# A post-norm decoder layer on one core: order of the cross attention's engines, and a last stage that shares its sums between TensorE and VectorE

## The chip, the core and the metric

The kernel runs on one core of a Trainium2 chip. The metric is the device time of one execution in microseconds, beside the same kernel before the change. Lower is better.

## What is computed

One decoder layer over 128 sequences of 64 tokens with 128 features, all float32. Self attention with 16 heads, whose scores pass a convolution over the heads, comes first; then the cross attention; then a mixture of eight experts, of which each token uses two. Each of the three ends with a residual and a layer norm without gain or bias:

```python
x = _layernorm(x + _L0_attn_ref(x, ...))
x = _layernorm(x + _L0_xattn_ref(x, ctx_1024, ctx_1024, ...))
x = _layernorm(x + _L0_ffn_ref(x, ...))

def _L0_xattn_ref(query, key, value, Wq, bq, Wk, bk, Wv, bv):
    Q = jnp.einsum('bsd,de->bse', query, Wq) + bq
    K = jnp.einsum('bsd,de->bse', key, Wk) + bk
    V = jnp.einsum('bsd,de->bse', value, Wv) + bv
    scores = jnp.einsum('bqe,bke->bqk', Q, K) * scale
    return jnp.einsum('bqk,bkv->bqv', jax.nn.softmax(scores, axis=-1), V)
```

The mixture takes for each token the two experts with the highest of eight gate scores, computes w2[e] (silu(w1[e] x) * (w3[e] x)) in both, and adds the two results with weights that come from the gate scores.

## The kernel before

The work runs in stages, one after the other: constants, self attention, cross attention, experts, the last stage (`combine`). 8,192 tokens make T = 64 tiles of 128; the cross attention and the last stage take them in 16 units of four tiles (TG = 4). x stays in SBUF in x_all.

**Cross attention** (`cross_attention`). Each engine has its own program, a `body(i, p)` of one iteration, which `skewed` runs for i from 0 to 20: eight iterations written out, then a loop, then the rest. Iteration i holds steps of up to six units: `stage(i, n, UNITS)` names unit i - n, so a unit passes through the iterations in steps 0 to 5. The order of the lines in `body` is the order in which the engine takes its steps; semaphores tie the engines together. A unit w's way:
- step 0: PE transposes x (L931) and the context (L939), ACT copies both to SBUF (L1076, L1079); x was fetched by ACT (`fetch_x1`, L1058) at the end of the iteration before
- step 1: PE makes the products q, k and v (`products`, L945, L948, L954), ACT copies q and k with their biases (L1084, L1087), DVE adds the bias of v (`bias_v`, L1149)
- step 2: PE scores (L967), DVE takes the row maximum off (L1156, L1158), ACT exponent (L1091), DVE `normalise` (L1163 to L1168)
- step 3: PE transposes the probabilities (L976), ACT copies them (L1096), PE multiplies with v (`outputs`, L990), DVE adds the residual and takes the moments (L1175 to L1190), POOL makes rstd and bias of the layer norm (L893, L895), ACT applies them (L1065) and puts x back (L1071)
- step 4: PE transposes the new x (`x2_transposes`, L999), ACT copies it (L1101), PE makes the gate scores (`gate`, L1008), DVE copies them (L1194)
- step 5: DVE picks the two experts and counts (`order_scores` to `count_rows`), PE ranks the tokens of each expert (`ranks`, L1018 to L1024), ACT makes powers and copies the rows (`fill_rows`, L1107), DVE makes weights and destinations (`mixer_weights`, `row_places`), and POOL scatters the rows to DRAM, eight indirect DMAs a unit (L907).

POOL takes in iteration i first rstd and bias of unit i - 3, then the scatters of unit i - 5. PSUM banks are shared, which is what most `need` lines guard.

**Experts** (`experts`). 135 tiles of 128 rows, one expert each. Each tile's results are scattered to the DRAM tensor `results` (L1384), at the place that the row carries. The places are made in `prepare` (`places`, L702): two rows of 512 B per token, in the order of the tokens.

**Last stage** (`combine`). For each unit SP loads both results of its 512 tokens (L1533), PE adds x and the two results by three products with the identity into one PSUM bank (L1544, L1548), DVE takes the moments of the sum (L1588, L1591), POOL makes rstd (L1573, L1576), DVE applies both to the PSUM bank (L1600) and ACT issues the store (L1560). Four buffers and four banks take turns.

Of the kernel before, what the change touches and what calls it, by code (L numbers as in the profile page):

```python
# [626 lines left out]
def prepare(nc, ps, consts, dram):  # L627

    with ExitStack() as ctx:
# [66 lines left out]
        def _(pool):  # L696
# [5 lines left out]
            nc.gpsimd.iota(places[:], pattern=[[TOP * P, T], [1, TOP]], base=0, channel_multiplier=TOP)  # L702
# [43 lines left out]
def cross_attention(nc, ps, consts, dram, x_all, rows, carried, tile_row, tile_weights):  # L746
# [11 lines left out]
    with ExitStack() as ctx:  # L758
# [164 lines left out]
        def _(pe):  # L923
# [18 lines left out]
            def products(u, p):  # L942
                pe.wait_ge(x1T_sb, u + 1)
                need(pe, q_sb, u)
                nc.tensor.matmul(ps_q, consts["xwq"][:], x1T[p][:], start=True, stop=True).then_inc(q_mm, 1)  # L945
                pe.wait_ge(cT_sb, u + 1)
# [80 lines left out]
            def body(i, p):  # L1027
                if (w := stage(i, 2, UNITS)) is not None:
                    scores(w, p)
                if (u := stage(i, 0, UNITS)) is not None:  # L1030
# [10 lines left out]
                if (w := stage(i, 3, UNITS)) is not None:  # L1041
                    outputs(w, 1 - p)
                if (w := stage(i, 4, UNITS)) is not None:
                    gate(w)
                if (w := stage(i, 5, UNITS)) is not None:
                    ranks(w)
# [7 lines left out]
        def _(act):  # L1054
# [18 lines left out]
            def copy_xT(u, p):  # L1073
                act.wait_ge(xt_mm, u + 1)
                need(act, q_mm, u - 1)
                nc.scalar.copy(x1T[p][:], ps_xt).then_inc(x1T_sb, 1)  # L1076
                act.wait_ge(ct_mm, u + 1)
# [36 lines left out]
            def body(i, p):  # L1114
                if (u := stage(i, 0, UNITS)) is not None:
                    copy_xT(u, p)
                if (w := stage(i, 2, UNITS)) is not None:
                    exponent(w, p)
                if (w := stage(i, 3, UNITS)) is not None:
# [8 lines left out]
                if (u := stage(i, -1, UNITS)) is not None:  # L1128
                    fetch_x1(u, 1 - p)
                if (w := stage(i, 3, UNITS)) is not None:  # L1130
                    layernorm_apply(w, 1 - p)
                    keep_x2(w, 1 - p)

# [4 lines left out]
        def _(dve):  # L1138
# [118 lines left out]
            def body(i, p):  # L1257
# [7 lines left out]
                if (u := stage(i, 1, UNITS)) is not None:  # L1265
                    bias_v(u, 1 - p)
# [3 lines left out]
                if (w := stage(i, 3, UNITS)) is not None:  # L1270
# [3 lines left out]
                if (w := stage(i, 3, UNITS)) is not None:  # L1274
                    moments_out(w, 1 - p)
                if (w := stage(i, 2, UNITS)) is not None:
                    normalise(w, p)
# [220 lines left out]
def combine(nc, ps, consts, results, x_all, out):  # L1498
# [3 lines left out]
    LAG, START = 2, 8  # L1502
    with ExitStack() as ctx:  # L1503
# [3 lines left out]
        def sem(name):  # L1507
            return ctx.enter_context(nc.semaphore("c2_" + name))

        parts = [tile(f"parts{p}", [P, TG, TOP, D]) for p in range(4)]  # L1510
        done = [tile(f"done{p}", [P, TG, D]) for p in range(4)]
        stats = [tile(f"stats{p}", [P, TG, 6]) for p in range(2)]
        mv = [tile(f"mv{p}", [P, TG, 2]) for p in range(2)]
        veps = [tile(f"veps{p}", [P, TG]) for p in range(2)]
        rstd = [tile(f"rstd{p}", [P, TG]) for p in range(2)]
        landed = [sem(f"landed{p}") for p in range(4)]
        stored = [sem(f"stored{p}") for p in range(4)]
        sum_mm, mv_done, veps_done, rstd_done, out_done = (
            sem(n) for n in ("sum_mm", "mv", "veps", "rstd", "out"))
        part_tiles = results.rearrange("(t p n) e -> p t (n e)", p=P, n=TOP)  # L1520
# [8 lines left out]
        def _(sp):  # L1529
            def body(i, p):  # L1530
                if (u := stage(i, 0, UNITS)) is not None:
                    need(sp, sum_mm, u - 3)
# [6 lines left out]
        def _(pe):  # L1539
            def body(i, p):  # L1540
                if (u := stage(i, 0, UNITS)) is not None:

                    need(pe, out_done, u - 3)
# [3 lines left out]
                    for n in range(TOP):  # L1547
# [114 lines left out]
```

## Time and profile before

| | us |
|---|---|
| runs: median (lowest to highest of 3) | 1210.86 (1210.39 to 1213.65) |
| the profiled execution's own time | 1213.57 |
| its span, first to last instruction | 1211.8 |
| busy: PE, DVE, ACT, POOL | 1041.6, 844.0, 718.7, 583.6 |
| cross attention, first fetch to last scatter issued | 513.85 to 764.4 |
| last stage, first load issued to end of span | 1158.0 to 1211.8 |

Busy times count what an engine executes, not what it waits for; a stage's limit is read from its own stretch. PE's matmuls overlap, so the start of one and the start of the next tell more than a single duration. A row of the timeline merges equal instructions that follow each other ("x4"); the time in brackets is how long the engine stood idle before it, and the releaser is what ended that.

### The profile page before, as it was taken

The numbers are of one execution on the slowest core, as the hardware profiler recorded it, in microseconds if no ns is written. First come the engines' busy times: TensorE is split into PE (matmuls) and PEld (weight loads), VectorE is DVE, ScalarE is ACT, GpSimd is POOL, SyncE is SP. The second block draws the span as 40 slices with busy tenths as digits, with TensorE's granted clock in tenths as the row PEclk, the third lists the DMA queues.
The fourth block names the chain that finished last, engine by engine and source line by source line (L and its number), as shares of the span: only waits on it lengthen the run. The fifth ranks groups of instructions, "written<-read, shape, count | busy, mean of one in ns | idle before, by whom it ended". The sixth has DMA issues, their size and how long they took to land. (4 is left out here: it accounts for less than half of the span.)

```text
span 1211.8 us, 29519 instructions
## 1 busy us (share of the span) xinstructions
PE 1041.6 (86%) x9255; PEld 774.0 (64%) x9255; DVE 844.0 (70%) x2225; ACT 718.7 (59%) x1335; POOL 583.6 (48%) x801
## 2 busy tenths in 40 slices
PE   2699999999999999676776751599999999999977
PEld 1355555555555555445554530599999999999923
DVE  1789899989999999327666666266666666666548
ACT  1688888888888888355654541355555555555400
POOL 1555555555555554103776677344444444444424
PEclk9899999999999999787777765699999999999979
DMA  3101010101010100021211112111111111111167
GB/s 73 36 10 37 10 36 9 35 9 35 9 35 9 35 0 1 2 61 36 67 62 59 36 46 63 44 50 47 48 46 46 47 47 46 45 48 46 36 191 225
DMA packets 76950, 55.09 MB, mean 45 GB/s; under 512 B 11206, under 2 KB 71760, under 8 KB 76896
## 3 DMA queue, kind: packets, MB, share of 16 engines
q1 hardware_dynamic: 56704, 33.13, 9.9%
q0 software_dynamic: 8416, 16.93, 4.2%
q10 hardware_dynamic: 11776, 4.36, 1.3%
q8 instruction: 27, 0.44, 0.2%
q14 instruction: 27, 0.22, 0.1%
HBM read 32.68 MB, written 22.16 MB: 45 GB/s over the span
## 5 line engine op out<-in xcount | busy, mean ns | idle before, releaser
L539 DVE SCALAR_TENSOR_TENSOR near<-ps,c_cw,near 128x512 f32<-128x512 f32 x256 | 177.2, 742 | 28.8 <-ACT near L445 28.8
L1477 DVE TENSOR_TENSOR f_hidden<-ps,f_silu 128x512 f32<-128x512 f32 x135 | 93.4, 692 | 131.5 <-ACT f_silu L1452 113.5
L1384 POOL DMA_INDIRECT results<-f_y,f_place x135 | 134.8, 998 | 33.8 <-POOL f_gate L1382 20.0
L305 PE MATMUL ps<-near,qT 128*64 128x512 f32 x512 | 138.0, 617 | 10.0 <-DVE near L547 10.0
L907 POOL DMA_INDIRECT rows<-row,to x128 | 125.5, 980 | 43.1 <-issue 42.8
L1408 PE MATMUL ps<-f_xT,f_w 128*128 128x128 f32 x1080 | 144.4, 277 | 0.0
L1413 PE MATMUL ps<-f_xT,f_w 128*128 128x128 f32 x1080 | 143.8, 276 | 0.0
L1422 PE MATMUL ps<-f_w,f_hidden 128*128 128x128 f32 x1080 | 142.7, 275 | 0.0
L1447 ACT COPY f_w<-w_all 128x512 f32 x135 | 83.6, 619 | 97.1 <-PE ps L1422 95.3
L199 POOL TENSOR_TENSOR near<-kpad,c_cw 128x1024 f32<-128x1024 f32 x64 | 121.7, 1923 | 35.7 <-ACT kpad L426 35.7
L1408 PEld LDWEIGHTS ps<-f_xT,f_w 128*128 128x128 f32 x1080 | 133.1, 194 | 0.0
L1413 PEld LDWEIGHTS ps<-f_xT,f_w 128*128 128x128 f32 x1080 | 132.6, 193 | 0.0
L1422 PEld LDWEIGHTS ps<-f_w,f_hidden 128*128 128x128 f32 x1080 | 131.2, 192 | 0.1
L1382 POOL TENSOR_TENSOR f_gate<-f_nought 1x1 f32<-1x1 f32 x135 | 24.7, 183 | 192.6 <-DVE f_y L1484 192.5
L1470 DVE COPY f_w<-w_all 128x1024 f32 x135 | 94.1, 697 | 32.1 <-issue 29.2
L305 PE MATMUL ps<-far,qT 128*64 128x384 f32 x512 | 105.1, 489 | 0.0
L445 ACT ACTIVATE near<-kpad,c_cwb,c_cw 128x512 f32<-128x512 f32 x128 | 97.4, 809 | 2.3
L1452 ACT ACTIVATE f_silu<-ps 128x512 f32<-128x512 f32 x135 | 80.6, 597 | 24.9 <-PE ps L1408 23.1
L463 ACT COPY probsT<-ps 128x512 f32<-128x512 f32 x128 | 74.3, 581 | 34.1 <-PE ps L317 34.0
L458 ACT ACTIVATE probs<-probs 128x1024 f32<-128x1024 f32 x64 | 67.4, 1053 | 33.6 <-DVE probs L561 32.8
L555 DVE TENSOR_REDUCE top<-ps 128x16 f32<-128x1024 f32 x64 | 77.6, 1213 | 13.8 <-PE ps L305 13.8
L328 PEld LDWEIGHTS ps<-vbd,probsT 128*64 128x64 f32 x2048 | 71.8, 140 | 22.9 <-issue 20.1
(203 smaller groups left out, 1920.8 us busy)
## 6 DMA issues: line engine op xcount, KB each, us to landing
f_row<-rows SPq DMA_DIRECT2D x135, 65.0 KB, 1.8
c_parts<-results SPq DMA_DIRECT2D x16, 512.0 KB, 4.7
staged<-in_L_ffn_w SPq DMA_DIRECT2D x24, 256.0 KB, 4.1
x_in<-in_x SPq DMA_DIRECT2D x16, 256.0 KB, 2.9
ctx_in<-in_ctx SPq DMA_DIRECT2D x16, 256.0 KB, 2.9
out<-c_done ACTq DMA_DIRECT2D x16, 256.0 KB, 4.1
results<-f_y,f_place POOLq DMA_INDIRECT x135, 2.3
rows<-row,to POOLq DMA_INDIRECT x128, 2.3
```

Of the source, the lines that this page charges most:

```text
L199: return nc.gpsimd.tensor_tensor(to[half][:, :, j:j + 2, :], kpad[p][:, :, t:t + S].unsqueeze(2).to_broadcast([P, NB, 2, S]), consts["cw"] ...
L305: last = nc.tensor.matmul(ps_s[s][64 * b:64 * b + 64, 0:columns], qT[p][:, (BT * s + b) * S:(BT * s + b + 1) * S], keys[half][:, BT * s + ...
L445: nc.scalar.activation(near[half][:, :, j, :], kpad[p][:, :, 0:S], ACT.Identity, bias=consts["cwb"][:, o:o + 1], scale=consts["cw"][:, o, ...
L539: nc.vector.scalar_tensor_tensor(out=near[half][:, :, j, :], in0=ps_k, scalar=consts["cw"][:, o, 1:2], in1=near[half][:, :, j, :], op0=ALU ...
L907: pool.indirect_dma_start(rows, bass.IndirectOffsetOnAxis(to[p][:, t, n:n + 1], 0), row[p][:, t, n, :], None).then_inc(scattered[p], 16)
L1384: pool.indirect_dma_start(results, bass.IndirectOffsetOnAxis(place[s][:, 0:1], 0), y[s][:], None, bounds_check=last_place, oob_is_err=Fals ...
L1408: last = nc.tensor.matmul(ps_1[p][:, cols], w13[p][:, 0, cols], xT[p][:], start=True, stop=True)
L1413: last = nc.tensor.matmul(ps_3[p][:, cols], w13[p][:, 1, cols], xT[p][:], start=True, stop=True)
L1422: last = nc.tensor.matmul(ps_y[p], hidden[p][:, cols], w2[p][:, cols], start=(f == 0), stop=(f == FC - 1))
L1447: nc.scalar.copy(w2[p][:], w_all[:, bass.ds(at + 2 * F, F)]).then_inc(w2_copied, 1)
L1470: nc.vector.tensor_copy(w13[p][:].rearrange("p m f -> p (m f)"), w_all[:, bass.ds(at, 2 * F)]).then_inc(w13_copied, 1)
L1477: nc.vector.tensor_tensor(hidden[p][:], ps_3[p], silu[p][:], ALU.mult).then_inc(hidden_done, 1)
```

## The change

In the cross attention only the order within `body` changes, on PE, ACT and DVE; what the steps do stays. `products` and `copy_xT` are each cut in two so that their halves can stand apart. In `prepare` the places are numbered by partition first, so that the two results of a partition's 64 tokens lie in one run of DRAM; a unit's load then reads 4 KB in one piece for each partition, where it read four pieces of 1 KB. In the last stage PE adds x and the first result, DVE adds the second from SBUF and keeps the sum in SBUF (`res`), takes the moments there, POOL makes rstd and bias, and ACT applies them; the store is issued one iteration later.

The diff, cut; in the three `body` functions the `if` line that guards each step is left out. The places, in `prepare`:

```diff
-            nc.gpsimd.iota(places[:], pattern=[[TOP * P, T], [1, TOP]], base=0, channel_multiplier=TOP)
+            nc.gpsimd.iota(places[:], pattern=[[TOP, T], [1, TOP]], base=0, channel_multiplier=TOP * T)
```

The cross attention's PE:

```diff
             def body(i, p):
                     scores(w, p)
+                    p_transposes(w, 1 - p)
                     x_transposes(u, p)
                     ctx_transposes(u, p)
-                    p_transposes(w, 1 - p)
+                    outputs_ready(w)
-                    products(u, 1 - p)
+                    q_products(u, 1 - p)
-                    outputs_ready(w)
+                    outputs(w, 1 - p)
+                    ranks(w)
+                    kv_products(u, 1 - p)
                     x2_transposes(w, p)
-                    outputs(w, 1 - p)
                     gate(w)
-                    ranks(w)
```

Its ACT:

```diff
             def body(i, p):
+                    copy_pT(w)
+                    exponent(w, p)
                     copy_xT(u, p)
-                    exponent(w, p)
-                    copy_pT(w)
+                    copy_cT(u, p)
+                    powers_of_gap(w)
                     copy_qk(u, 1 - p)
-                    powers_of_gap(w)
                     fill_rows(w, 1 - p)
                     copy_x2T(w)
-                    fetch_x1(u, 1 - p)
                     layernorm_apply(w, 1 - p)
                     keep_x2(w, 1 - p)
+                    fetch_x1(u, 1 - p)
```

Its DVE:

```diff
                     near_scores(w)
                     count_rows(w)
-                    bias_v(u, 1 - p)
+                    layernorm_stats(w, 1 - p)
+                    moments_out(w, 1 - p)
                     mixer_weights(w, 1 - p)
                     row_places(w, 1 - p)
-                    layernorm_stats(w, 1 - p)
+                    bias_v(u, 1 - p)
+                    normalise(w, p)
                     copy_gate(w)
-                    moments_out(w, 1 - p)
-                    normalise(w, p)
```

The last stage, in the order constants, loads, PE, ACT, POOL, DVE; what is removed besides is the old application on DVE and POOL's step for eps:

```diff
-    LAG, START = 2, 8
+    LAG, START = 3, 8
-        part_tiles = results.rearrange("(t p n) e -> p t (n e)", p=P, n=TOP)
+        part_tiles = results.rearrange("(p t n) e -> p t (n e)", p=P, n=TOP)
...
-                    for n in range(TOP):
-                        last = nc.tensor.matmul(ps_sum[p], consts["ident"][:], parts[p][:, :, n, :],
-                                                start=False, stop=(n == TOP - 1))
-                    last.then_inc(sum_mm, 1)
+                    nc.tensor.matmul(ps_sum[p], consts["ident"][:], parts[p][:, :, 0, :],
+                                     start=False, stop=True).then_inc(sum_mm, 1)
...
+            def apply(w, s):
+                q = s % 2
+                act.wait_ge(bias_done, w + 1)
+                need(act, stored[s], 4 * (w - s))
+                for t in range(TG):
+                    last = nc.scalar.activation(done[s][:, t, :], res[s][:, t, :], ACT.Identity,
+                                                bias=bias[q][:, t:t + 1], scale=rstd[q][:, t:t + 1])
+                last.then_inc(out_done, 1)
...
+                    nc.gpsimd.tensor_tensor(rstd[q][:], veps[q][:], consts["mhalf"][:], ALU.pow)
+                    pool.drain()
+                    nc.gpsimd.tensor_tensor(bias[q][:], minus[q][:], rstd[q][:], ALU.mult).then_inc(bias_done, 1)
...
+                need(dve, out_done, w - 3)
+                nc.vector.tensor_tensor(res[s][:], ps_sum[s].rearrange("p (t e) -> p t e", t=TG),
+                                        parts[s][:, :, 1, :], ALU.add).then_inc(res_done, 1)
+                dve.wait_ge(res_done, w + 1)
+                for t in range(TG):
+                    nc.vector.bn_stats(stats[:, t, :], res[s][:, t, :])
+                dve.drain()
+                for t in range(TG):
+                    nc.vector.bn_aggr(mv[:, t, :], stats[:, t, :])
+                dve.drain()
+                need(dve, bias_done, w - 1)
+                nc.vector.tensor_scalar(veps[q][:], mv[:, :, 1], EPS, None, ALU.add)
+                nc.vector.tensor_scalar(minus[q][:], mv[:, :, 0], -1.0, None, ALU.mult).then_inc(veps_done, 1)
```

How the order of the instructions changes, at two places. First PE in one full iteration of the cross attention, before, from the scores (xkT, xqT) to the gate scores (c_gateT); the ranks follow:

```order
L967 MATMUL ps<-xkT,xqT 64x64 x8
L931 MATMUL ps<-c_ident,x_1 128x128 x4
L939 MATMUL ps<-c_ident,ctx_in 128x128 x4
L976 MATMUL ps<-c_ident,xweights 128x128 x2
L945 MATMUL ps<-x1T,c_xwq 128x512
L948 MATMUL ps<-ctxT,c_xwk 128x512
L954 MATMUL ps<-c_xwv,ctxT 64x128 x8
L999 MATMUL ps<-c_ident,x_1 128x128 x4
L990 MATMUL ps<-xv,xprobsT 64x128 x8
L1008 MATMUL ps<-c_gateT,x2T 128x8 x4
```

and now, from the scores to k's product; v, the second layer's transposes (L1001) and the gate scores follow:

```order
L969 MATMUL ps<-xkT,xqT 64x64 x8
L978 MATMUL ps<-c_ident,xweights 128x128 x2
L931 MATMUL ps<-c_ident,x_1 128x128 x4
L939 MATMUL ps<-c_ident,ctx_in 128x128 x4
L945 MATMUL ps<-x1T,c_xwq 128x512
L992 MATMUL ps<-xv,xprobsT 64x128 x8
L1020 MATMUL ps<-carried_b,c_ones_b 128x32
L1023 MATMUL ps<-both_b,c_ones_b 128x24
L1023 MATMUL ps<-both_b,c_ones_b 128x16
L1023 MATMUL ps<-both_b,c_ones_b 128x8
L1026 MATMUL ps<-both_b,c_below_b 128x32
L950 MATMUL ps<-ctxT,c_xwk 128x512
```

The transposes of the probabilities (xweights) and the output products (xv, xprobsT) stand ahead of k and v now, the ranks (both_b) too, and the second layer's transposes come last.

Second DVE in the same stage, before, from bias_v (xv) past mixer weights and row places to the moments:

```order
L1149 TENSOR_TENSOR xv<-ps,c_xbv 128x512
L1237 TENSOR_TENSOR kept<-powers,near 128x64
L1239 TENSOR_REDUCE power_sum<-kept 128x8
L1242 RECIPROCAL row<-power_sum 128x8
L1243 COPY row<-c_tokens 128x8
L1248 TENSOR_TENSOR picked<-chosen,ps 128x64
L1250 TENSOR_SCALAR region<-placef 128x8
L1252 TENSOR_REDUCE offset<-picked 128x8
L1255 TENSOR_TENSOR to<-region,offset 128x8
L1175 TENSOR_TENSOR xres<-ps,x_all 128x512
L1180 BN_STATS xstats<-xres 128x6 x4
L1184 BN_AGGR xmv<-xstats 128x2 x4
```

and now, from the residual (xres) on; the last of the row places, bias_v, normalise and the gate copy follow:

```order
L1182 TENSOR_TENSOR xres<-ps,x_all 128x512
L1187 BN_STATS xstats<-xres 128x6 x4
L1191 BN_AGGR xmv<-xstats 128x2 x4
L1196 TENSOR_SCALAR xveps<-xmv 128x4
L1197 TENSOR_SCALAR xminus<-xmv 128x4
L1244 TENSOR_TENSOR kept<-powers,near 128x64
L1246 TENSOR_REDUCE power_sum<-kept 128x8
L1249 RECIPROCAL row<-power_sum 128x8
L1250 COPY row<-c_tokens 128x8
L1255 TENSOR_TENSOR picked<-chosen,ps 128x64
L1257 TENSOR_SCALAR region<-placef 128x8
L1259 TENSOR_REDUCE offset<-picked 128x8
```

Residual and moments stand ahead of mixer weights and row places now, and no bias_v is between them and the counting of the rows.

## Rows read from the trace of the kernel before

**Rows 1.** Windows by stage: length, busy PE, PEld, DVE, ACT, POOL, clock, DMA, GB/s.

```profile
562.00:706.00 144.00, 103.81 (x866) 73.62 (x863) 94.93 (x540) 77.68 (x172) 100.81 (x122) 0.76 0.18 56
767.00:1153.00 386.00, 380.23 (x3375) 379.61 (x3375) 231.03 (x540) 201.28 (x406) 159.04 (x271) 0.99 0.17 45
1158.00:1212.00 54.00, 44.88 (x96) 19.12 (x96) 39.99 (x192) 0.00 (x0) 19.31 (x32) 0.88 0.76 233
```

**Rows 2.** Who waited for whom, cross attention: us in total, times, longest us.

```profile
ACT x L1065 <- POOL xbias L895: 91.3, 16, 7.6
POOL xrstd L893 <- DVE xminus L1190: 57.1, 14, 25.1
```

**Rows 3.** Timeline of POOL, cross attention: start us, us, line, [idle before <-releaser].

```profile
561.25 1.01 POOL L893 TENSOR_TENSOR xrstd<-xveps,c_mhalf 128x4 f32<-128x4 f32 x1 [11.16 <-DVE xminus L1190]
...
562.50 0.18 POOL L904 TENSOR_TENSOR xgate<-xnought 1x1 f32<-1x1 f32 x1
...
613.67 0.20 POOL L895 TENSOR_TENSOR xbias<-xminus,xrstd 128x4 f32<-128x4 f32 x1
...
705.40 1.04 POOL L893 TENSOR_TENSOR xrstd<-xveps,c_mhalf 128x4 f32<-128x4 f32 x1 [0.39 <-DVE xminus L1190]
...
717.29 1.04 POOL L893 TENSOR_TENSOR xrstd<-xveps,c_mhalf 128x4 f32<-128x4 f32 x1
...
729.20 1.04 POOL L893 TENSOR_TENSOR xrstd<-xveps,c_mhalf 128x4 f32<-128x4 f32 x1
```

**Rows 4.** Timeline of DVE, one iteration of the cross attention.

```profile
607.25 0.69 DVE L1149 TENSOR_TENSOR xv<-ps,c_xbv 128x512 f32<-128x512 f32 x1 [2.50 <-PE ps L990]
607.85 0.22 DVE L1237 TENSOR_TENSOR kept<-powers,near 128x64 f32<-128x64 f32 x1
...
610.06 0.69 DVE L1175 TENSOR_TENSOR xres<-ps,x_all 128x512 f32<-128x512 f32 x1
...
612.29 0.41 DVE L1163 TENSOR_REDUCE xtotal<-xprobs 128x4 f32<-128x256 f32 x1
...
613.50 0.37 DVE L1200 MAX8 ordered<-gates 128x8 f32<-128x8 f32 x4
...
617.48 0.17 DVE L1233 TENSOR_TENSOR carried<-carried,unit_sum 128x8 f32<-128x8 f32 x1
```

**Rows 5.** Timeline of ACT, the same stretch.

```profile
613.90 1.65 ACT L1065 ACTIVATE x<-xres,xbias,xrstd 128x128 f32<-128x128 f32 x4 [5.50 <-POOL xbias L895]
...
616.20 0.58 ACT L1076 COPY x1T<-ps 128x512 f32<-128x512 f32 x1
...
620.53 0.66 ACT L1058 COPY x<-x_all 128x512 f32 x1
```

**Rows 6.** Timeline of PE, the same stretch.

```profile
612.24 1.12 PE L967 MATMUL ps<-xkT,xqT 128*64 128x64 f32 x16 [3.11 <-DVE gates L1194]
613.30 1.12 PE L931 MATMUL ps<-c_ident,x 128*128 128x128 f32 x4
...
615.06 0.63 PE L976 MATMUL ps<-c_ident,xweights 128*128 128x128 f32 x2
...
619.65 0.67 PE L990 MATMUL ps<-xv,xprobsT 64*64 64x128 f32 x16
```

**Rows 7.** Timeline of PE, last stage.

```profile
1162.00 3.78 PE L1548 MATMUL ps<-c_parts,c_ident 128*128 128x512 f32 x4 [1.88 <-DMA c_parts<-results]
...
1168.63 1.02 PE L1544 MATMUL ps<-x_all,c_ident 128*128 128x512 f32 x2
...
1202.10 1.02 PE L1544 MATMUL ps<-x_all,c_ident 128*128 x2
```

**Rows 8.** Timeline of DVE, last stage, its last instructions.

```profile
1206.14 2.85 DVE L1600 TENSOR_SCALAR c_done<-ps,c_mv,c_rstd 128x128 f32<-128x128 f32 x8
```

**Rows 9.** DMA queues, 1156 to 1212 us: packets, MB, share of 16 engines.

```profile
q1 hardware_dynamic: 8448, 8.39, 48.9%
q10 hardware_dynamic: 8448, 4.20, 24.6%
```

More of the change, by code:

```diff
@@ L940, in ctx_transposes, with q_products @@
                 last.then_inc(ct_mm, 1)
-            def products(u, p):
+            def q_products(u, p):
                 pe.wait_ge(x1T_sb, u + 1)
@@ L1029, in body @@
                     scores(w, p)
+                if (w := stage(i, 3, UNITS)) is not None:
+                    p_transposes(w, 1 - p)
                 if (u := stage(i, 0, UNITS)) is not None:
@@ L1076, in copy_xT, with copy_cT @@
                 nc.scalar.copy(x1T[p][:], ps_xt).then_inc(x1T_sb, 1)
+            def copy_cT(u, p):
                 act.wait_ge(ct_mm, u + 1)
@@ L1114, in body @@
             def body(i, p):
+                if (w := stage(i, 3, UNITS)) is not None:
+                    copy_pT(w)
+                if (w := stage(i, 2, UNITS)) is not None:
+                    exponent(w, p)
                 if (u := stage(i, 0, UNITS)) is not None:
                     copy_xT(u, p)
-                if (w := stage(i, 2, UNITS)) is not None:
-                    exponent(w, p)
-                if (w := stage(i, 3, UNITS)) is not None:
-                    copy_pT(w)
+                    copy_cT(u, p)
+                if (w := stage(i, 5, UNITS)) is not None:
+                    powers_of_gap(w)
                 if (u := stage(i, 1, UNITS)) is not None:
@@ L1127, in body @@
                     copy_x2T(w)
-                if (u := stage(i, -1, UNITS)) is not None:
-                    fetch_x1(u, 1 - p)
                 if (w := stage(i, 3, UNITS)) is not None:
@@ L1132, in body @@
                     keep_x2(w, 1 - p)
+                if (u := stage(i, -1, UNITS)) is not None:
+                    fetch_x1(u, 1 - p)
             fetch_x1(0, 0)
@@ L1264, in body @@
                     count_rows(w)
-                if (u := stage(i, 1, UNITS)) is not None:
-                    bias_v(u, 1 - p)
+                if (w := stage(i, 3, UNITS)) is not None:
+                    layernorm_stats(w, 1 - p)
+                    moments_out(w, 1 - p)
                 if (w := stage(i, 5, UNITS)) is not None:
@@ L1510, in combine @@
         parts = [tile(f"parts{p}", [P, TG, TOP, D]) for p in range(4)]
+        res = [tile(f"res{p}", [P, TG, D]) for p in range(4)]
         done = [tile(f"done{p}", [P, TG, D]) for p in range(4)]
-        stats = [tile(f"stats{p}", [P, TG, 6]) for p in range(2)]
-        mv = [tile(f"mv{p}", [P, TG, 2]) for p in range(2)]
+        stats = tile("stats", [P, TG, 6])
+        mv = tile("mv", [P, TG, 2])
         veps = [tile(f"veps{p}", [P, TG]) for p in range(2)]
+        minus = [tile(f"minus{p}", [P, TG]) for p in range(2)]
         rstd = [tile(f"rstd{p}", [P, TG]) for p in range(2)]
+        bias = [tile(f"bias{p}", [P, TG]) for p in range(2)]
         landed = [sem(f"landed{p}") for p in range(4)]
         stored = [sem(f"stored{p}") for p in range(4)]
-        sum_mm, mv_done, veps_done, rstd_done, out_done = (
-            sem(n) for n in ("sum_mm", "mv", "veps", "rstd", "out"))
-        part_tiles = results.rearrange("(t p n) e -> p t (n e)", p=P, n=TOP)
+        sum_mm, res_done, veps_done, bias_done, out_done = (
+            sem(n) for n in ("sum_mm", "res", "veps", "bias", "out"))
+        part_tiles = results.rearrange("(p t n) e -> p t (n e)", p=P, n=TOP)
         out_tiles = out.rearrange("(t b) s e -> (b s) t e", b=BT)
@@ L1555, in _, with store @@
         def _(act):
+            def apply(w, s):
[6 more added lines that the diff above has]
+                last.then_inc(out_done, 1)
+            def store(z, s):
+                act.wait_ge(out_done, z + 1)
+                act.dma_start(out_tiles[:, bass.ds(TG * z, TG), :], done[s][:]).then_inc(stored[s], 16)
             def body(i, p):
-                if (z := stage(i, 2, UNITS)) is not None:
-                    s = (p - 2) % 4
-                    act.wait_ge(out_done, z + 1)
-                    act.dma_start(out_tiles[:, bass.ds(TG * z, TG), :], done[s][:]).then_inc(stored[s], 16)
+                if (w := stage(i, 2, UNITS)) is not None:
+                    apply(w, (p - 2) % 4)
+                if (z := stage(i, 3, UNITS)) is not None:
+                    store(z, (p - 3) % 4)
             run(act, body)
@@ L1606, in body @@
                     moments(w, (p - 1) % 4)
-                if (z := stage(i, 2, UNITS)) is not None:
-                    apply(z, (p - 2) % 4)
             run(dve, body)
```

33 lines of the change are left out of this document (7 added, 26 removed).

## The prediction

> **What bounds the kernel now.** I read the stages by windows first, then who waited for whom in the two stages that the change touches, then the timelines of single engines there. The profiled execution took 1213.57 us (span 1211.8), the median of the runs is 1210.86: the sums below are differences, made against the profiled execution and then taken off the median, which lies 2.7 us lower.
>
> In the cross attention PE is busy for 103.8 of 144 us and POOL for 100.8 [rows 1]: no engine is full. The list of waits shows a ring that is closed through POOL: ACT waits for POOL's bias (91.3 us in all), POOL waits for DVE's moments (57.1 us) [rows 2]. POOL's timeline prices it. One iteration's POOL work is rstd, bias and eight scatters. Where POOL didn't have to wait, at the end of the stage, one rstd followed the other after 729.20 - 717.29 = 11.91 us. From 561.25 to 705.40 us eleven periods took 144.15 us, 13.10 each [rows 3]. So **POOL's own work is the floor, and about 1.2 us per iteration is waiting above it**. The reader should see in DVE's timeline why the moments come late: the engine stands 2.5 us in front of bias_v (waiting for PE's output products), then does the mixer weights and row places, and only then residual and moments [rows 4]. On PE the output products stand behind the products of k and v and the second layer's transposes, and start 7.4 us after the scores; before these PE waited 3.1 us for DVE's copy of the gate scores [rows 6].
>
> In the last stage PE paces: from 1168.63 to 1202.10 us its 13 periods took 33.47 us, 2.575 each, with no gap between, for three f32 products against the identity, two instructions each [rows 7].
>
> **The cross attention, step by step.** Outputs and moments move ahead. The new rings, from rows at the clock that they had:
>
> Ring over POOL. From bias done: ACT's four applications and the copy into x_all, 616.20 - 613.90 = 2.30, the fetch of x1 that now stands behind them, 0.66 [rows 5]; PE's transposes of x and context, 615.06 - 613.30 = 1.76; the q product, 0.86 to 1.9 (a pair of such instructions: a third of 2.575 at the full clock, half of the 3.78 of four at the low one [rows 7]); outputs 0.67 [rows 6]; DVE from residual to the end of the moments, 612.29 - 610.06 = 2.23, with a 0.12 copy that goes elsewhere [rows 4]. That is 8.4 to 9.5 us. POOL is back from its scatters only at 11.91 - 1.3 = 10.6 us after that bias. So the moments are there first, and POOL doesn't wait.
>
> Ring between DVE and PE. Scores 1.06, probability transposes 0.63, x and context 1.76, q 0.86 to 1.9, outputs 0.67 [rows 6, 7]; moments 2.23, mixer and places 610.06 - 607.85 = 2.21 at most (0.35 of it waiting for ranks), bias_v 607.85 - 607.25 = 0.60, normalise 613.50 - 612.29 = 1.21 [rows 4]: 11.2 to 12.3 us. This one is close to POOL's 11.91. It takes scores, x and context at the low clock, as the rows have them: the granted clock of this stretch was 0.76 [rows 1], so both levels, 1.2 and 2.4 GHz, occur in it. I take a period of 12.0 us, between the floor and the slow end of this ring: 144.15 - 11 x 12.0 = **12.1 us less**. Bounds: 13.1 at the floor; 10 if every period is 12.2.
>
> The moves that cost nothing: x1's fetch behind the application is in the first ring, and is what PE's transposes then wait for; the probability transposes ahead of x delay PE only while x1 isn't there anyway. The ranks, now ahead of k and v, wait for DVE's count; that ends in row 617.48 [rows 4], 4.2 us after the ordering began, and outputs come later than that. Row filling must be through before the scatters start, 12 us after the bias before; outputs end 6.2 to 7.3 us after it (the first ring less the moments), and between them lie only the ranks, k's product and its copy. If k and v were late, the second layer's copy and the application behind it on ACT would be late next.
>
> The way into the stage: the first scatter now starts at 562.50 us, behind moments that were DVE's last step of that iteration [rows 3]. With moments first, bias_v (0.60) and POOL's rstd and bias (1.04 + 0.20 and a gap, 1.3) leave the chain up to it, and outputs come earlier by k, v and the second layer's transposes, less the 0.66 fetch and the earlier probability transposes. I take **2.0 us less**, bounds 0 and 4: an earlier row of the same iteration isn't there to compare. After 705.40 us POOL doesn't wait now [rows 3], so nothing is gained there.
>
> **The expert stage.** Its arithmetic and order stay. Only the destinations of its 135 result scatters change: a partition's rows of results lie together (64 tiles x 2 x 512 B = 64 KB) and the next partition's 64 KB further. I cost that at nothing: PE is busy for 380 of the 386 us of this stage [rows 1], and a scatter has eight tiles of buffer before anyone waits for it.
>
> **The last stage.** PE drops one of three products: 2.575 x 2/3 = 1.72 per unit. DVE gets residual, statistics and two small steps, the same forms as residual to moments in the cross attention, 2.23 [rows 4], and loses the application. ACT gets four applications, 1.65 [rows 5], and keeps the issue of the store. POOL has rstd, a drain and the bias, the 1.3 from above and somewhat more. So DVE becomes the pace, 2.23. First parts were used at 1162.00 us, and four instructions took 3.78 us there, at the low clock [rows 7]: two take 1.9, so the first sum is ready at 1163.9. The second needs four more: six after 1162.00, four at 3.78 and two at the 0.66 that all ten up to 1168.63 took on average [rows 7], at 1167.1. From there 15 units x 2.23 end at 1200.6 us; POOL 1.3, ACT 1.65, and from the last application to the end of the span the 2.8 us that it takes now (1211.8 - 1208.99 [rows 8]): 1206.4, with some 0.2 of semaphores 1206.6. That is **5.2 us less**. Its cover is the transfers: reads took 48.9% and writes 24.6% of the 16 engines in a window of 56 us [rows 9], 27.4 and 13.8 us of all engines, 1.71 and 0.86 per unit, together 2.57. But four units are loaded ahead, the reads come in pieces four times as long, and if nothing got faster in them the last unit would still have landed by 1158 + 2 + 27.4 + 11 x 0.86 = 1197, before DVE reaches it (1198.4). Bounds: 0.2 less, if transfers pace every unit with 2.57; 7 less, if both the first two sums come as fast as the later ones.
>
> **Sum:** 12.1 + 2.0 + 5.2 = 19.3 us less: 1213.57 becomes 1194.3, and against the median 1210.86 - 19.3 is **1191.5** (1191.56). A measurement of this kernel can tell about 0.3%, 3.6 us.
>
> **The rivals.**
> 1. *The ring between DVE and PE binds instead of POOL.* For it: 11.2 to 12.3 us by rows of which some stand at the low clock; with every PE step low it reaches 13. Against it: DVE's wait in front of bias_v and PE's wait for the gate copy, the idle time that would be used up, are 2.5 and 3.1 us per iteration [rows 4, 6]. The stage then keeps its 13.1 us period and only the last stage gains, 1205.7. Chance 0.12.
> 2. *Transfers pace the last stage.* For it: 1.71 + 0.86 is just today's period [rows 9]. Against it: PE has no gap that a late transfer would leave [rows 7]. 14.1 + 0.2 less: 1196.6. Chance 0.08. That the 4 KB pieces are not made (the address pattern stays cut in 1 KB) ends here or changes nothing, since DVE paces.
> 3. *PE at 1.2 GHz in the last stage.* PE would be busy for 1.72 of 2.23 us, and idle time is what came before every low stretch here; at the low clock four instructions take 3.78 [rows 7] and PE paces: 1163.9 + 15 x 3.78 = 1220.6, then 2.2 + 1.3 + 1.65 + 2.8: 1228.6, 16.8 more; with 14.1 less, 1213.6. Against it: the gaps of 0.5 us are a sixth of the 3.1 us that stood before the slow scores of rows 6. Chance 0.04.
> 4. *Slower: the new spacing of results slows the reads.* All 128 partitions read 4 KB each at steps of 64 KB, a power of two. If reads took twice as long per byte, 54.8 us, the transfers would pace: 1158 + 2 + 54.8 + 9 of stores between = 1223.8, then 2.2 + 1.3 + 1.65 + 2.8 = 1231.8, 20 us more; with 14.1 less, 1216.8. It decides from 1.8 times on: below that the cross attention's gain outweighs it. No row shows steps of 64 KB; the nearest, steps of 1 KB, ran at these 27.4 us. Chance 0.04.
>
> The Trainium skill has a rule that speaks against the change here ("DMA: Bandwidth & Descriptors", section "Latency and other measured facts"): rows at large power-of-two pitches in HBM copy slower, 207 GB/s at 512 KiB against 214 when padded, and 103 at 4 MiB. It gives nothing at 64 KiB; by its value for 512 KiB the reads would take 3% longer and the sum would stay, by that for 4 MiB it would be rival 4. No run here shows it yet.
>
> **How the numbers follow.** Forecast 0.72, rivals 0.12, 0.08, 0.04, 0.04. The forecast's own range is 1186.8 (13.1 + 4 + 7 less) to 1200.7 (10 + 0 + 0.2 less). With rival 2 it holds 0.80; the tails of the forecast and the unknown clock take it to 1185 and 1203. Faster by over 0.3%: forecast, rivals 1 and 2, 0.92. Within 0.3%: rival 3, 0.04. Slower: rival 4, 0.04.
>
> **What would show it.** Right: POOL's rstd follow each other by 11.9 to 12.2 us from the first scatter on, and its wait for the moments falls from 57.1 us by some 15; DVE's wait for PE before bias_v is gone; the first scatter starts near 560.5 us; in the last stage DVE's residuals follow by 2.2 to 2.3 us and PE has gaps. Wrong: POOL still waits for DVE in each iteration (rival 1); DVE waits for sums, and PE for transfers (rival 2, 4) or PE's instructions take 0.9 us each to the end (rival 3).

## The result, and the profile after

The changed kernel took 1195.78 us (median of 4 runs, 1194.72 to 1196.79), the kernel before 1212.26 (4 runs). The ratio of the two is put at 0.9869, with a 95% interval of 0.9855 to 0.9883: about 15.9 us less. (The quotient of the two medians alone would be 0.9864, 16.5 us; below, kernels are compared by their ratios to the kernel before.) The profiled execution took 1194.72 us, its span is 1193.0. The forecast was 19.3 us less (1191.5, range 1185 to 1203): right in direction and range, and too large by 3.4 us. The mechanism of both parts held; the size of the last stage's part didn't.

The changed kernel by windows, for the stages of [rows 1] (same columns):

```profile
560.00:704.00 144.00, 107.96 (x922) 73.12 (x921) 108.00 (x614) 86.69 (x185) 111.05 (x133) 0.77 0.19 60
752.00:1138.00 386.00, 379.81 (x3375) 379.19 (x3375) 231.03 (x540) 201.30 (x406) 159.37 (x271) 0.99 0.17 45
1142.70:1193.00 50.30, 33.36 (x64) 12.25 (x64) 34.32 (x176) 26.35 (x64) 19.32 (x32) 0.84 0.78 251
```

All four engines do more in the same 144 us of the cross attention. The expert stage is untouched. The last stage takes 50.3 us from its first load, where it took 53.8, and DVE, not PE, is the busiest in it (34.3 us against 33.4).

Its waits in the cross attention, beside [rows 2]:

```profile
POOL xrstd L893 <- DVE xminus L1197: 42.0, 3, 22.6
ACT x L1068 <- POOL xbias L895: 35.4, 15, 6.3
DVE xres L1182 <- PE ps L992: 33.8, 14, 6.2
```

and POOL's timeline, beside [rows 3]:

```profile
558.35 1.01 POOL L893 TENSOR_TENSOR xrstd<-xveps,c_mhalf 128x4 f32<-128x4 f32 x1 [10.12 <-DVE xminus L1197]
...
559.91 0.18 POOL L904 TENSOR_TENSOR xgate<-xnought 1x1 f32<-1x1 f32 x1 [0.28 <-DVE to L1262]
570.82 1.14 POOL L893 TENSOR_TENSOR xrstd<-xveps,c_mhalf 128x4 f32<-128x4 f32 x1
...
607.85 0.20 POOL L895 TENSOR_TENSOR xbias<-xminus,xrstd 128x4 f32<-128x4 f32 x1
...
617.69 0.95 POOL L907 DMA_INDIRECT rows<-row,to  x1 [0.30 <-issue]
...
690.59 1.04 POOL L893 TENSOR_TENSOR xrstd<-xveps,c_mhalf 128x4 f32<-128x4 f32 x1
...
714.40 1.05 POOL L893 TENSOR_TENSOR xrstd<-xveps,c_mhalf 128x4 f32<-128x4 f32 x1
```

POOL waited for the moments 14 times before; now it does so three times, all while the pipeline fills. From 570.82 to 714.40 twelve periods took 143.58 us, 11.97 each, without a wait for the moments. What is late next is on DVE: it stands idle for the outputs, 2.4 us per iteration on average, which costs nothing as long as POOL is full. DVE in one such iteration, beside [rows 4]:

```profile
615.73 0.69 DVE L1182 TENSOR_TENSOR xres<-ps,x_all 128x512 f32<-128x512 f32 x1 [2.80 <-PE ps L992]
...
617.90 0.16 DVE L1197 TENSOR_SCALAR xminus<-xmv 128x4 f32<-128x4 f32 x1
...
619.63 0.69 DVE L1156 TENSOR_TENSOR xv<-ps,c_xbv 128x512 f32<-128x512 f32 x1
```

and PE, beside [rows 6]:

```profile
608.61 1.12 PE L969 MATMUL ps<-xkT,xqT 128*64 128x64 f32 x16 [1.47 <-DVE gates L1201]
...
611.12 1.11 PE L931 MATMUL ps<-c_ident,x 128*128 128x128 f32 x4 [0.77 <-ACT x L1061]
...
612.88 1.92 PE L945 MATMUL ps<-x1T,c_xwq 128*128 128x512 f32 x2
614.72 0.71 PE L992 MATMUL ps<-xv,xprobsT 64*64 64x128 f32 x16
```

The moments end at 618.06 us, POOL's last scatter of the unit before at 618.64: 0.6 us of slack. The outputs start 6.1 us after the scores, where it was 7.4.

In the last stage, DVE's timeline (the units' residuals, and inside two units the rows around the gaps):

```profile
1148.43 0.69 DVE L1606 TENSOR_TENSOR c_res<-ps,c_parts 128x512 f32<-128x512 f32 x1 [12.30 <-PE ps L1557]
...
1151.39 0.69 DVE L1606 TENSOR_TENSOR c_res<-ps,c_parts 128x512 f32<-128x512 f32 x1 [0.58 <-PE ps L1557]
...
1162.14 0.38 DVE L1613 BATCH_NORM_AGGREGATE c_mv<-c_stats 128x2 f32<-128x6 f32 x4
1162.59 0.17 DVE L1616 TENSOR_SCALAR c_veps<-c_mv 128x4 f32<-128x4 f32 x1
1162.67 0.16 DVE L1617 TENSOR_SCALAR c_minus<-c_mv 128x4 f32<-128x4 f32 x1
1162.74 0.69 DVE L1606 TENSOR_TENSOR c_res<-ps,c_parts 128x512 f32<-128x512 f32 x1
...
1164.94 0.16 DVE L1617 TENSOR_SCALAR c_minus<-c_mv 128x4 f32<-128x4 f32 x1
1165.20 0.69 DVE L1606 TENSOR_TENSOR c_res<-ps,c_parts 128x512 f32<-128x512 f32 x1
...
1166.87 0.38 DVE L1613 BATCH_NORM_AGGREGATE c_mv<-c_stats 128x2 f32<-128x6 f32 x4
1167.40 0.17 DVE L1616 TENSOR_SCALAR c_veps<-c_mv 128x4 f32<-128x4 f32 x1
...
1184.67 0.69 DVE L1606 TENSOR_TENSOR c_res<-ps,c_parts 128x512 f32<-128x512 f32 x1
```

Up to 1162.74 us five periods took 11.35, 2.27 each; from there nine took 21.93, 2.44 each. The extra time stands in small gaps: ahead of the residual 0.26 us between the starts instead of 0.07, ahead of veps 0.53 instead of 0.45. At first I put this down to the transfers, since PE's weight loads wait 15.5 us for the reads. The experiments say otherwise, and the rows did already. PE and DVE around one such read:

```profile
1169.88 1.13 PE L1557 MATMUL ps<-c_parts,c_ident 128*128 128x512 f32 x2 [0.98 <-DMA c_parts<-results]
...
1172.38 0.69 DVE L1606 TENSOR_TENSOR c_res<-ps,c_parts 128x512 f32<-128x512 f32 x1
```

PE waits for the read, but its sum is ready 1.4 us before DVE takes it; the other sums from the first slow unit on are ready 1.7 to 2.7 us ahead.

### The profile page after: what moved, and what is told of

It reads as the page before. It is cut to its first block and busy times, and to the rows that moved or that the text cites. A ratio compares the mean times of both kernels' runs of the same rounds, so it can differ in the third digit from the quotient of the medians.

```text
span 1193.0 us, 29540 instructions
## 1 busy us (share of the span) xinstructions
PE 1029.4 (86%) x9223; PEld 761.0 (64%) x9223; DVE 839.5 (70%) x2209; ACT 749.9 (63%) x1399; POOL 585.1 (49%) x801
## 5 line engine op out<-in xcount | busy, mean ns | idle before, releaser
L1388 POOL TENSOR_TENSOR f_gate<-f_nought 1x1 f32<-1x1 f32 x135 | 24.7, 183 | 192.1 <-DVE f_y L1490 192.0
L458 ACT ACTIVATE probs<-probs 128x1024 f32<-128x1024 f32 x64 | 67.4, 1054 | 33.4 <-DVE probs L561 32.5
L1448 ACT COPY f_xT<-ps 128x128 f32<-128x128 f32 x135 | 35.8, 265 | 81.6 <-PE ps L1406 81.6
```

## The experiments

**The two parts apart.** `cross_only` takes the whole last stage and the places from the kernel before; `last_only` takes only these from the changed one.

> The new order in the cross attention alone; places and last stage as before. Theory (the parts add up, and the cross attention has nearly all of the gain): in the two profiles the stretch up to the experts shortened by 13.9 us when 0.95 us, by which everything before the stage lay earlier, is taken off; so about 13.5 to 14 us less than before, a ratio near 0.9886, POOL's rstd 11.9 to 12.0 us apart. Rival (the gains depend on one another, or the earlier start of the experts is given back later): under 10 us less, above 0.992.

> The new numbering of places and the new last stage alone; the cross attention keeps its old order. Theory (parts add up): the last stage ran 50.3 us from its first load to the end of the span where it ran 53.8, and the experts 0.5 us less: 3.5 to 4 us less than before, ratio near 0.997; DVE's residuals 2.27 us apart in the first units, about 2.44 later. Rival (my forecast's size, DVE paces throughout): 5.2 us less, 0.9957. Rival (64 KB spacing makes the experts' scatters slower and the stage's gain is lost): 0 or slower.

Measured: 0.9901 (0.9886 to 0.9916), 12.0 us less, and 0.9971 (0.9959 to 0.9983), 3.5 us less. They add up to 15.5 of 15.9, so within the intervals the parts are independent. The last stage is as its profile says. The cross attention is worth 12.0 (10.2 to 13.8 by the interval), where the two profiles showed 13.9. A second execution of the old order suggests why; POOL in `last_only`:

```profile
561.26 1.01 POOL L893 TENSOR_TENSOR xrstd<-xveps,c_mhalf 128x4 f32<-128x4 f32 x1 [11.83 <-DVE xminus L1190]
...
703.63 1.04 POOL L893 TENSOR_TENSOR xrstd<-xveps,c_mhalf 128x4 f32<-128x4 f32 x1 [0.48 <-DVE xminus L1190]
```

Here the eleven periods took 142.37 us, not 144.15 [rows 3]: the waits vary from execution to execution. The full engine varied less: eleven periods took 132.2 us in the changed kernel, and up to 133.1 (in `cross_only`) in the five other profiled executions whose cross attention is the same.

**Is POOL the period?** One idle power on POOL behind each unit's scatters, in the changed kernel and in the one before:

```diff
+        spare = tile("t_spare", [P, TG])
...
-                need(pool, opened, w)
+                need(pool, opened, 2 * w)
...
                                                 row[p][:, t, n, :], None).then_inc(scattered[p], 16)
+                nc.gpsimd.tensor_tensor(spare[:], consts["eps"][:, 0:TG], consts["mhalf"][:, 0:TG],
+                                        ALU.pow).then_inc(opened, 1)
```

> The changed kernel with one idle power of 128x4 more on POOL behind each unit's scatters (1.04 us a piece, result unused). Theory (POOL's own work is the period of the cross attention): 15 periods longer by 1.04 to 1.1, 15 to 17 us more than the changed kernel, so about the time of the kernel before. Rival (the ring DVE-PE sets the 12.0 us, POOL has slack): under 5 us more.

> The same idle power on POOL in the kernel before. Theory (there POOL waits 1.2 us per iteration for DVE's moments, so the added 1.04 disappears in that wait until about 705 us, and counts only in the last four or five units, in which POOL didn't wait): 4 to 6 us more than before. Rival (POOL is the period there too): 15 us more.

Measured: 0.9983 (0.9973 to 0.9993), 13.8 us more than the changed kernel, and 1.0035 (1.0026 to 1.0045), 4.2 us more than the kernel before. The first is a little short of the 15 to 17 us that I expected, the second is within its 4 to 6. POOL in the changed kernel with the added power:

```profile
570.60 1.00 POOL L894 TENSOR_TENSOR xrstd<-xveps,c_mhalf 128x4 f32<-128x4 f32 x1
...
726.42 1.00 POOL L894 TENSOR_TENSOR xrstd<-xveps,c_mhalf 128x4 f32<-128x4 f32 x1
```

Twelve periods of 12.99, against 11.97: the added power counts in every one. In the kernel before it counts only at the end; POOL there:

```profile
561.52 1.01 POOL L894 TENSOR_TENSOR xrstd<-xveps,c_mhalf 128x4 f32<-128x4 f32 x1 [11.17 <-DVE xminus L1193]
...
706.63 1.00 POOL L894 TENSOR_TENSOR xrstd<-xveps,c_mhalf 128x4 f32<-128x4 f32 x1
...
719.51 1.00 POOL L894 TENSOR_TENSOR xrstd<-xveps,c_mhalf 128x4 f32<-128x4 f32 x1
```

Eleven periods of 13.19 (13.10 without it), then one of 12.88 where it was 11.91. So POOL was not the bound before and is now.

The other way, POOL's power becomes a product, L893:

```diff
-                nc.gpsimd.tensor_tensor(rstd[p][:], veps[p][:], consts["mhalf"][:, 0:TG], ALU.pow)...
+                nc.gpsimd.tensor_tensor(rstd[p][:], veps[p][:], consts["mhalf"][:, 0:TG], ALU.mult)...
```

> The changed kernel, but in the cross attention POOL's power is a product of the same shape (its square root is left out, so the normalised values and with them the choice of experts differ); only the cross attention's period is read. A product of this shape takes POOL 0.20 us where the power takes 1.04, so its own work falls from 11.91 to 11.07 us. Theory (POOL is the bound, and the ring DVE-PE comes next at about 11.2, the 11.97 of the changed kernel less the 0.77 us that PE still waits for x in each iteration): periods of 11.1 to 11.4 us, 8 to 11 us less up to the experts. Rival (the ring DVE-PE was the bound all along): periods stay at 12.0.

Measured: 0.9772 (0.9752 to 0.9792), 11.8 us less than the changed kernel; the experts' part of that is not to be compared, since other experts are chosen. POOL:

```profile
568.66 0.21 POOL L893 TENSOR_TENSOR xrstd<-xveps,c_mhalf 128x4 f32<-128x4 f32 x1
...
705.30 0.21 POOL L893 TENSOR_TENSOR xrstd<-xveps,c_mhalf 128x4 f32<-128x4 f32 x1
```

Twelve periods of 11.39: below POOL's 11.97, above the 11.07 that POOL would now need; the last power starts 9.1 us earlier than in the changed kernel, within the 8 to 11 expected. The next bound is at 11.4. POOL now waits for DVE's places (4.1 us in these twelve periods), which fits the ring DVE-PE (11.2 to 12.3 in the forecast, 11.2 by PE's slack); that this ring is the next bound was not tried by itself.

**Which engine's order matters?** `dve_old`: DVE's `body` as before, PE's and ACT's as changed.

```diff
-                    layernorm_stats(w, 1 - p)
-                    moments_out(w, 1 - p)
+                    bias_v(u, 1 - p)
                     mixer_weights(w, 1 - p)
                     row_places(w, 1 - p)
-                    bias_v(u, 1 - p)
-                    normalise(w, p)
+                    layernorm_stats(w, 1 - p)
                     copy_gate(w)
+                    moments_out(w, 1 - p)
+                    normalise(w, p)
```

> The changed kernel with DVE's steps of the cross attention in the old order (the moments behind the v bias, mixer weights and row places); PE and ACT keep the new one. Theory (the moments must follow the outputs at once): the v bias now waits for v's products, which stand behind outputs, ranks and k on PE, so the moments end some 5 us later after the bias of the layer norm than the 10.0 us that the changed kernel takes, and the period becomes 14 to 16.5 us: 30 to 60 us slower than the changed kernel, slower than before too. Rival (PE's order alone brings the gain): within 3 us of the changed kernel.

Measured: 1.0292 (1.0274 to 1.0310), 35 us slower than before, 51 slower than the changed kernel; POOL's periods are 16.0 us (176.24 for eleven), as expected. Two of its waits, 560 to 745 us:

```profile
DVE xv L1156 <- PE ps L956: 73.2, 12, 7.0
POOL xrstd L893 <- DVE xminus L1197: 58.7, 12, 14.1
```

PE's and ACT's new order without DVE's is worse than none: PE puts v last, and a DVE that still wants v first waits some 6 us for it with the moments queued behind. So the gain needs DVE's list to agree with PE's. PE's and ACT's lists were not undone singly; what DVE's new list is worth without them is open.

**What paces the last stage?** First the transfers: `old_places` numbers the places as before (1 KB pieces again), `half_stores` stores two tiles of four.

```diff
-                act.dma_start(out_tiles[:, bass.ds(TG * z, TG), :], done[s][:]).then_inc(stored[s], 16)
+                act.dma_start(out_tiles[:, bass.ds(TG * z, TG // 2), :], done[s][:, 0:TG // 2, :]).then_inc(stored[s], 16)
```

> The changed kernel with the old numbering of places, so the reads come in pieces of 1 KB again; the arithmetic of the last stage stays new. Theory (the 16 DMA engines pace the second half, and reads cost 27.4 us of all engines in 1 KB pieces against 25.5 in 4 KB pieces): later units 1.71 + 0.86 = 2.57 us apart instead of 2.44, the first sum 0.3 us later, the last stage 1.5 to 2 us longer than in the changed kernel. Rival (DVE sets the pace, the pieces don't matter): no difference that the profile shows in the pitch. Rival (the 64 KB spacing costs something): the last stage gets shorter.

> The changed kernel, but the last stage stores only two of each unit's four tiles; half of the output is left unwritten. Theory (reads and writes together fill the DMA engines in the second half): 0.43 us per unit of writes less, so DVE paces with 2.27 us to the end, nine units lose 0.17 each: 1.5 us less in the last stage, with the shorter last store up to 2. PE's waits for the loads, 15.5 us on the weight side in the changed kernel, nearly vanish. Rival (four buffers and the landing time of a read pace it, not the engines' load): the later units stay 2.4 us apart.

Measured: 0.9888 (0.9873 to 0.9903) and 0.9876 (0.9861 to 0.9891); neither can be told from the changed kernel. My theory fell in both. DVE in `half_stores`:

```profile
1165.36 0.68 DVE L1606 TENSOR_TENSOR c_res<-ps,c_parts 128x512 f32<-128x512 f32 x1
...
1167.81 0.69 DVE L1606 TENSOR_TENSOR c_res<-ps,c_parts 128x512 f32<-128x512 f32 x1
...
1187.28 0.69 DVE L1606 TENSOR_TENSOR c_res<-ps,c_parts 128x512 f32<-128x512 f32 x1
```

The nine later periods take 21.92 us, against 21.93; in `old_places` from 1164.44 to 1186.35 us 21.91. Single periods agree too (2.45, 2.43, 2.42, 2.33, then 2.67). With half of the writes the time that the reads took changed (27.3 us of all engines, against 25.5), the periods didn't; that speaks for the program and not the transfers. The slower periods begin with unit 7 (counted from 0), the first that DVE takes inside its loop over registers, and 2.67 is where the loop turns. `unrolled` writes all units out:

```diff
-            skewed(engine, UNITS, LAG, START, body, turn=4)
+            for i in range(UNITS + LAG):
+                body(i, i % 4)
```

> The changed kernel with the last stage's sixteen units written out, without the loop over registers (units 7 to 14 on DVE ran in the loop). Theory: with half of the writes, and with 1 KB pieces, the later residuals stayed exactly as far apart (2.46, 2.43, 2.42, 2.33, 2.67 us, repeating by four), and DVE's extra time stands in gaps ahead of two of its instructions, so the loop's own register work on DVE costs 0.17 per unit, not the transfers: all residuals 2.27 apart, 9 x 0.17 = 1.5 us less than the changed kernel. Rival (transfers pace after all, 25.5 + 13.7 us of all engines in 16 units): the later pitch stays near 2.44. Rival (the longer program has to be fetched): a unit here and there waits, and no gain is left.

Measured: 0.9861 (0.9843 to 0.9878), 1.0 us less than the changed kernel, within both intervals. The rows settle it; DVE in `unrolled`:

```profile
1152.70 0.69 DVE L1607 TENSOR_TENSOR c_res<-ps,c_parts 128x512 f32<-128x512 f32 x1 [0.52 <-PE ps L1558]
...
1184.47 0.68 DVE L1607 TENSOR_TENSOR c_res<-ps,c_parts 128x512 f32<-128x512 f32 x1
```

Fourteen periods of 2.27, no slower half; from first load (1143.92 us) to the end 49.2 us instead of 50.3, 1.1 of the 1.5 us expected.

**Going on from there.** `bias_dve` moves the layer norm's bias from POOL to DVE, behind the mixer weights; `last_pool` is `unrolled` with the two small steps on POOL (and without the drain that stood ahead of them on DVE); `both` joins them.

```diff
-                nc.gpsimd.tensor_tensor(bias[p][:], minus[p][:], rstd[p][:], ALU.mult).then_inc(bias_done, 1)
...
+            def norm_bias(w, p):
+                dve.wait_ge(rstd_done, w + 1)
+                nc.vector.tensor_tensor(bias[p][:], minus[p][:], rstd[p][:], ALU.mult).then_inc(bias_done, 1)
```

```diff
+                    nc.gpsimd.tensor_tensor(veps[q][:], mv[q][:, :, 1], consts["eps"][:], ALU.add)
+                    nc.gpsimd.tensor_tensor(minus[q][:], nought[:], mv[q][:, :, 0], ALU.subtract)
...
-                nc.vector.tensor_scalar(veps[q][:], mv[:, :, 1], EPS, None, ALU.add)
-                nc.vector.tensor_scalar(minus[q][:], mv[:, :, 0], -1.0, None, ALU.mult).then_inc(veps_done, 1)
```

> The changed kernel with the layer norm's bias of the cross attention made on DVE, behind the mixer weights, instead of on POOL. POOL's own work falls by that instruction and its gap, about 0.3 us, to 11.6. Theory (POOL is the bound, other rings lie below 11.6): periods of 11.6 to 11.7 us, 13 x 0.33 = 4 us less than the changed kernel. Rival (DVE's ring grows by the added instruction and the wait for the root, and binds): periods of 12 or more, no gain.

> The changed kernel with the last stage written out, and with its two small steps (variance plus eps, mean times minus one) on POOL instead of DVE. Theory (DVE is the pace): residuals 2.05 to 2.12 us apart instead of 2.27, 15 x 0.15 to 0.2 = 2.3 to 3 us less than with the written-out stage alone; POOL's longer chain gives 0.4 back once at the end. Rival (the transfers are just behind DVE: 39.2 us of all engines for 16 units, 2.45 a unit): DVE waits for sums in the second half and under 1 us is gained.

> Both of these together: if the parts add up, 4 us in the cross attention, 1 by the written-out loop and 2 by the small steps, 7 us less than the changed kernel, ratio to the kernel before near 0.981. If the rings of the cross attention bind at 12.0, about 3 us less, 0.9845.

Measured: 0.9946 (0.9930 to 0.9962), 0.9847 (0.9829 to 0.9864) and 0.9914 (0.9896 to 0.9932). `bias_dve` is 9.3 us slower than the changed kernel, its periods are 12.74 us (twelve from 571.37 to 724.28). Its waits, 560 to 706 us:

```profile
PE ps L967 <- DVE gates L1203: 32.4, 12, 3.9
...
POOL xgate L902 <- DVE to L1264: 13.3, 12, 1.1
DVE xbias L1199 <- POOL xrstd L893: 13.3, 11, 2.4
```

DVE now stands 1.2 us per iteration for the root, and behind it in DVE's queue are the places, the v bias, the weights and the gate copy that PE's scores wait for. The ring DVE-PE had 0.6 us to spare, if it is what `pool_less` showed at 11.39, and was handed 1.4: 11.39 + 1.2 + 0.16 (the instruction) is 12.75. The rival of that expectation came; my theory priced the instruction and took the wait as nearly nothing. `both` missed both of its numbers for the same reason: the loss of 9.3 us and the gain of `last_pool`, 2.7, make 0.9924, and 0.9914 was measured.

`last_pool` is the fastest of the kernels that leave nothing out, 1193.40 us, though its interval overlaps that of the changed kernel. From the first load (1145.64 us) its last stage takes 46.6 us, 2.6 less than in `unrolled`; 2.3 to 3 was expected. DVE's residuals in it, with two rows of PE:

```profile
1154.23 0.69 DVE L1613 TENSOR_TENSOR c_res<-ps,c_parts 128x512 f32<-128x512 f32 x1 [0.76 <-PE ps L1559]
...
1165.87 0.66 DVE L1613 TENSOR_TENSOR c_res<-ps,c_parts 128x512 f32<-128x512 f32 x1
...
1172.91 1.12 PE L1559 MATMUL ps<-c_parts,c_ident 128*128 128x512 f32 x2 [0.72 <-DMA c_parts<-results]
...
1174.07 0.69 DVE L1613 TENSOR_TENSOR c_res<-ps,c_parts 128x512 f32<-128x512 f32 x1
...
1174.91 1.12 PE L1559 MATMUL ps<-c_parts,c_ident 128*128 128x512 f32 x2
...
1176.07 0.69 DVE L1613 TENSOR_TENSOR c_res<-ps,c_parts 128x512 f32<-128x512 f32 x1
...
1182.30 0.66 DVE L1613 TENSOR_TENSOR c_res<-ps,c_parts 128x512 f32<-128x512 f32 x1
```

Six periods of 1.94, then eight of 2.05: in the second half ACT waits for earlier stores to leave its buffers, a wait that the changed kernel doesn't have:

```profile
ACT c_done L1571 <- DMA out<-c_done: 5.0, 7, 1.0
```

The stores are not all: the residuals at 1174.07 and 1176.07 start 0.04 us after their sums, the first of which PE began 0.72 us late, when its read had landed. So transfers, stores and reads, seem to be the bound behind DVE, at about 2.05 us per unit; that is read from these rows, and neither was tried by itself.

## Why the prediction was right, and where not

**Cross attention, steady part: right.** Eleven periods of 12.02 us against the 12.0 forecast, POOL without waits for the moments, shown by the added and the removed power. The ring over POOL came out at 10.0 us (bias done 608.05, moments 618.06), above my 8.4 to 9.5: from the outputs' start to the residual it took 1.0 us instead of 0.67, and the moments took 2.3. It stayed under POOL's 10.6, so it cost nothing. Rival 1 (DVE and PE bind) is refuted, but by 0.6 us only.

**The way in: 2.0 forecast, 0.8 to 2.0 measured.** The step that opens the first scatter (L904) starts at 559.91 instead of 562.50 us, and 0.94 of that lay ahead of the stage (the self attention's last layer norm begins on POOL at 509.22 us, where it was 510.16). That leaves 1.65; in `cross_only`, with that step at 561.45, it is 1.1. By POOL's power just ahead of it, from which the eleven periods are counted, it is 1.96 here (558.35 instead of 561.25, less 0.94) and 0.8 to 1.6 in the five other executions of the new order.

**Experts: right.** 380 us of PE in 386, as before.

**Last stage: the term "15 units x 2.23" was mis-sized.** Fourteen of those periods took 33.28 us instead of 31.2, 2.1 more: 0.04 each because DVE's own chain is 2.27, and 0.17 in each of nine for the loop's register work. The second sum came 0.4 us earlier than worked out. Together 1.7 of the 5.2 us are missing, as measured (3.5). Rival 2 (transfers at 2.57) did not come, though by the time alone its 1196.6 us lies nearer to the 1195.78 than the forecast does: only the rows and the written-out stage tell them apart. Rival 3 (PE at 1.2 GHz) did not come either: the two instructions of a product take 1.02 us, at a granted clock of 1.00 from 1151.3 to 1182 us, which is the level of 2.4 GHz. Nor did rival 4: at 64 KB steps the reads took 25.5 us of all engines, in `old_places` 25.9. The rule of the Trainium skill ("DMA: Bandwidth & Descriptors", section "Latency and other measured facts") about large power-of-two pitches names none as small as this one, and the trace shows no loss at it. The 4 KB pieces were made, as 2304 packets on the queue of the reads show where it was 8448 [rows 9]; that they bring anything was not shown.

**From the profile to the median: the rest.** Made against the profiled execution, the sum gave 1194.3, and the profiled execution of the changed kernel took 1194.72. That it comes so near is partly luck: the 1.7 us missing in the last stage were made up by 0.94 ahead of the cross attention and 0.53 between its last power and the first load of the last stage (428.30 instead of 428.83 us), both of which the sum had at nothing. I took the same 19.3 off the median, 1191.5, and the median is 1195.78. The profiled execution of before lay 2.7 us above the median shown, with periods of 13.10 where another execution of the same order had 12.94: so part of what the change removed may be waiting that a usual run has less of. With two profiled executions of the old order this is argued, not shown.

## What to carry to other kernels

Find the engine whose own work per iteration is the floor, and ask for each in-order queue what stands ahead of the step which that engine waits for; change the lists of both ends together, since one alone can cost more than it gives. Before moving a step to an engine with idle time, price the wait that comes with it and everything queued behind that wait. When a wait disappears, a gain worked out from one execution can be too large against the median: the waits of that execution may be longer than usual, as 144.15 against 142.37 us were here.

## What the runs showed of the hardware

The register loop costs DVE 0.17 us on average in a unit of 2.27. The extra stands in front of the residual (0.13 to 0.26 us between the starts instead of 0.07) and of veps (up to 0.09 more), which wait for counts that come from registers, and is largest, 0.40, where the loop turns. The statistics wait for such a count too and start no later (0.72 us after the residual in both). The written-out stage has none of it, and its longer code shows no stall: its fourteen periods are 2.26 to 2.28 us each. It removes loop and register counts together, so which of the two costs what was not shown. The Trainium skill ("Runtime: NRT & Kernel Launch", section "Instruction fetch mechanics") says that a taken branch whose target is not in the current window breaks the prefetch of instructions, and that this is one reason why kernels prefer written-out code. The trace fits it with the 0.40 us at the turn, though no run here shows whether a fetch is what costs them. The larger part of the 1.5 us, 1.1, stands away from the turn.

The time that packets take is no fixed price. The same 8.39 MB of reads took 25.5 us of all engines in the changed kernel (50.1% of 51 us), 24.7 in `unrolled` and 27.3 in `half_stores`, where fewer writes ran beside them. Adding the shares of reads and writes, 1.59 + 0.86 per unit, gave a pace of 2.45 that looked like the measured 2.44 and was not its cause: the stage ran at 1.94 to 2.05 once DVE let it.
